# A token-embedding, state-space and low-rank layer on one core: another order of the last batch's output, two silus under one table, and more states of the third token block summed by ScalarE and GpSimd

## The chip, the core and the metric

The program runs on one core of a Trainium2 chip, in float32 throughout. The metric is the device time of one launch in microseconds (us). The engines are TensorE (PE in the profile; its weight loads are PEld), VectorE (DVE), ScalarE (ACT), GpSimd (POOL) and SyncE (SP, which only issues transfers).

## The reference, cut to what matters

The input is 8 sequences ("batches" below) of 512 tokens.

```python
h = einsum('c,cbsr,cdr->bsd', probs, E_in[:, x], W_out)      # embedding, 1024 wide
u = layernorm(h)
x, z = split(u @ in_proj_w)                                  # 2048 channels each
xc = silu(conv4(x) + conv_b)                                 # causal, along the tokens
dt_r, B, C = rmsnorms(x_proj_w @ xc)                         # 64, 16 and 16 wide
dt = softplus(dt_proj_w @ dt_r + dt_bias)
for t in tokens:                                             # 2048 channels x 16 states
    s[n] = exp(dt * A[n]) * s[n] + dt * B[n, t] * xc[:, t]
    ys[:, t] = sum over n of s[n] * C[n, t]
y = (ys + D * xc) * silu(z)
h = h + y @ out_proj_w                                       # the "O" products
v = layernorm(h)
out = h + v @ W + b + (low-rank part, chosen by a softmax of 4 scores)   # the "W" products
```

## The kernel before

Channels lie on the 128 partitions, in 16 tiles; a batch has 4 groups of 4 tiles. Its scan takes 64 **steps**: 4 groups times 16 states. In a step each of the group's 4 tiles gets one `exp` on ScalarE (`dA_ps`, two PSUM banks, L1642), one product on GpSimd (`dBx`, a ring of 6 buffers, L664) and one scan instruction over the 512 tokens on VectorE (`h_sb`, L1293). TensorE then turns the 4 tiles so that tokens lie on the partitions (`hT_ps`, two banks, L780), one **token block** `tb` of 128 tokens after another. There C is one number per partition, so VectorE multiplies and adds into `y_acc` in one instruction (L1113). For the fourth block (tb 3) ScalarE scales (`y_part`, L1453) and GpSimd adds (L584) instead, in 15 of 16 steps. For the third block (tb 2) ScalarE scales into `y_third` (L1461) and GpSimd adds (L603) in the steps that `THIRD` lists, 13 of 64; in the others VectorE does it. `by_vector` says which.

After a group's 16 states `y_acc` is turned back (`y_back`, L793), VectorE adds D times xc (L1124), GpSimd multiplies with silu(z) (L680), and the result `xcg` goes to `y_spill` in memory.

All else is laid beside the scan by hand. A step has 4 **slots**, a batch 256, and tables give the slot of each piece of work on each engine; every engine walks its own program in slot order and waits on semaphores. Iteration b scans batch b. "Behind" is the output of batch b-1: for each half `tp` of its tokens the O products from weights and spilled y (`w_ring` and `y_ring`, 4 buffers each, loaded by SyncE; L831), the layer norm, turned rows copied by ScalarE (`h2nT`, L1552), the scores, the W products (L867), the low-rank products (L888) and the store. "Ahead" is the input of batch b+1: the X tiles (L932) with their convolution on VectorE, a silu per pair of tiles (L1409), and the `x_proj` products `XP` (L957). The z tiles of batch b are made in it (L932, L1429), and `z_silu` runs silu over two tiles at a time: ScalarE loads the silu table, computes, and loads the exp table again (L1438, L1439). TensorE follows VectorE by a step: the turning of step s can start when the step's four scans are done.

Iteration 7 has no "ahead". Iteration 8 (the **tail**) has no scan: only the "behind" of batch 7, in the same order as beside a scan, for each half first all O products, then the norm, then all W products, in the two banks of `f_ps`.

Of the kernel before, what the change touches and what calls it, by code (L numbers as in the profile page):

```python
# [30 lines left out]
HALVES = ((0, 0), (1, 31))  # L31

O_SLOT = {4 * h + 38 * half + 4 * (kp + 1) + m: (tp, half, kp, m)
          for tp, h in HALVES for half in range(2) for kp in range(-1, 8) for m in range(4)}
T_SLOT = {4 * (h + 19) + j: (tp, j) for tp, h in HALVES for j in range(4)}
FL_SLOT = {4 * (h + 20) + m: (tp, m) for tp, h in HALVES for m in range(8)}
W_SLOT = {4 * (h + 22) + 18 * half + 4 * k + m: (tp, half, k, m)
          for tp, h in HALVES for half in range(2) for k in range(4) for m in range(4)}
RT_SLOT = {4 * (h + 24) + 3: tp for tp, h in HALVES}
LR_SLOT = {4 * (h + 26) + 18 * half: (tp, half) for tp, h in HALVES for half in range(2)}  # L40
# [57 lines left out]
def by_vector(S, tb):  # L100
# [1660 lines left out]
```

## Time and profile before

| | |
|---|---|
| time, median of 3 runs | 4527.73 us (4506.81 to 4531.11) |
| time of the profiled execution | 4522.16 us |
| its span, first to last instruction | 4520.4 us |
| first scan, and the first scan of batch 3 and of batch 7 | 165.8, 1729.9 and 3809.9 us |
| end of the last scan | 4298.6 us |
| VectorE, PE, GpSimd, ScalarE busy | 88%, 84%, 80%, 59% of the span |

The span starts with some 166 us of preparation, then come eight scans of about 520 us (the last one 489), and from 4298.6 us on the tail of 222 us. Busy shares are averages over these three parts, so the parts have to be read apart. In the views' rows on busy time the columns are the stretch, its us, then PE, PEld, DVE, ACT and POOL busy us (with instructions), the granted TensorE clock, the DMA engines' share and GB/s. "Idle before", in square brackets, is the time that an engine stood still just before an instruction, with what released it; on VectorE and GpSimd an instruction's own duration overlaps the next one's start, so that the distance from start to start is what one costs.

### The profile page before, as it was taken

The page shows a single profiled execution, that of the slowest core. Times are in us where ns is not written, and L with a number is a line of the kernel's source. Part 1 is how long each engine was busy: PE and PEld are TensorE (multiplying, and loading weights), DVE is VectorE, ACT ScalarE, POOL GpSimd, SP SyncE. Part 2 cuts the span into 40 slices and gives each one's busy share as a digit, 9 for nine tenths or more (in the row PEclk, how much of TensorE's full clock was granted, in tenths as well). Part 3 has the DMA queues.
Part 4 walks back from the last instruction along what each step waited for, and adds up shares of the span by engine and source line. Part 5 has one row for each costly group of instructions (what it writes and reads, how often), then busy time and mean ns, then how long its engine had stood idle before and what let it go on. Part 6 is the DMA issues. An engine that isn't in the chain of part 4 may idle for free.

```text
span 4520.4 us, 53121 instructions
## 1 busy us (share of the span) xinstructions
PE 3796.4 (84%) x15905; PEld 2165.2 (48%) x15905; DVE 3961.8 (88%) x4728; ACT 2671.4 (59%) x4006; POOL 3605.6 (80%) x3084
## 2 busy tenths in 40 slices
PE   7777668898898888888898988888888987978798
PEld 4444445454444544454454544444444544444444
DVE  2788999999999999999999999999999999989910
ACT  2466656666567666666666665666666665665500
POOL 0577889888898889888898888978888888989800
PEclk9788869999999999999999999999999999999999
DMA  5344335464454545454454545555454544544454
GB/s 176 106 143 141 94 104 169 139 192 147 160 182 160 159 152 170 149 181 150 153 189 148 172 141 181 162 168 161 141 171 144 189 146 150 185 144 152 137 164 148
DMA packets 368176, 702.75 MB, mean 155 GB/s; under 512 B 32289, under 2 KB 138929, under 8 KB 367762
## 3 DMA queue, kind: packets, MB, share of 16 engines
q1 hardware_dynamic: 226160, 434.79, 29.5%
q10 hardware_dynamic: 140194, 260.37, 18.0%
q0 software_dynamic: 1536, 4.20, 0.3%
q8 instruction: 129, 2.11, 0.2%
q14 instruction: 157, 1.29, 0.1%
HBM read 573.13 MB, written 126.10 MB: 155 GB/s over the span
## 4 chain that ended last, share of the span: by engine, by line
DVE 27%; PE 26%; POOL 21%; issue 19%; ACT 5%; DMA 1%; ACTq 0%; DVEq 0%; POOLq 0%; SPq 0%
POOL dBx L664 14%; DVE h_sb L1293 12%; DVE y_acc L1113 8%; PE f_ps L831 7%; PE hT_ps L780 6%; POOL y_acc L584 4%; PE f_ps L867 3%; PE m_ps L932 3%; PE f_ps L760 2%; ACT dA_ps L1642 2%; POOL y_acc L603 2%; ACT y_part L1453 1%; DVE xcg L1124 1%; PE x_ps L957 1%; DVE dt_sb L1131 1%
## 5 line engine op out<-in xcount | busy, mean ns | idle before, releaser
L664 POOL TENSOR_TENSOR dBx<-u_sb,b_row 128x512 f32<-128x512 f32 x2048 | 2562.9, 1274 | 338.0 <-DVE h_sb L1293 335.8
L1293 DVE TENSOR_TENSOR_SCAN h_sb<-dA_ps,dBx 128x512 f32<-128x512 f32 x2048 | 2458.8, 1212 | 153.5 <-ACT dA_ps L1642 81.4
L1642 ACT ACTIVATE dA_ps<-dt_sb,a_sb 128x512 f32<-128x512 f32 x2048 | 1405.2, 689 | 813.8 <-DVE h_sb L1293 785.7
L780 PE MATMUL hT_ps<-ident,h_sb 128*128 128x128 f32 x8192 | 1333.7, 290 | 459.5 <-DVE y_acc L1113 373.6
L780 PEld LDWEIGHTS hT_ps<-ident,h_sb 128*128 128x128 f32 x8192 | 1009.9, 149 | 1467.6 <-DVE y_acc L1113 564.6
L831 PE MATMUL f_ps<-w_ring,y_ring 128*128 128x512 f32 x2048 | 1048.2, 604 | 0.0
L1113 DVE SCALAR_TENSOR_TENSOR y_acc<-hT_ps,c_now,y_acc 128x512 f32<-128x512 f32 x1368 | 993.7, 726 | 52.4 <-PE hT_ps L780 48.7
L584 POOL TENSOR_TENSOR y_acc<-y_acc,y_part 128x512 f32<-128x512 f32 x448 | 571.5, 1276 | 197.3 <-ACT y_part L1453 197.3
L867 PE MATMUL f_ps<-w_ring,h2nT 128*128 128x512 f32 x1024 | 541.8, 621 | 26.7 <-DVE res L1165 26.7
L1453 ACT ACTIVATE y_part<-hT_ps,c_now 128x512 f32<-128x512 f32 x448 | 306.8, 685 | 237.3 <-PE hT_ps L780 235.3
L932 PE MATMUL m_ps<-lowT,m_ring 128*128 128x512 f32 x736 | 388.4, 654 | 47.0 <-DVE cz L1179 32.7
L831 PEld LDWEIGHTS f_ps<-w_ring,y_ring 128*128 128x128 f32 x2048 | 324.8, 194 | 61.2 <-issue 61.2
L932 PEld LDWEIGHTS m_ps<-lowT,m_ring 128*128 128x128 f32 x736 | 140.4, 206 | 211.2 <-issue 140.4
L867 PEld LDWEIGHTS f_ps<-w_ring,h2nT 128*128 128x128 f32 x1024 | 166.4, 199 | 58.9 <-issue 58.9
L957 PEld LDWEIGHTS x_ps<-wx_sb,cz 128*128 128x128 f32 x960 | 141.8, 192 | 97.3 <-issue 97.3
L680 POOL TENSOR_TENSOR xcg<-xcg,szg 128x512 f32<-128x512 f32 x128 | 160.1, 1273 | 13.4 <-DVE xcg L1124 8.5
L573 POOL TENSOR_TENSOR u_sb<-u_sb,dt_sb 128x512 f32<-128x512 f32 x128 | 160.5, 1277 | 12.6 <-DVE dt_sb L1131 12.6
L1176 DVE SCALAR_TENSOR_TENSOR cz<-m_ps,cw_sb,cz 128x511 f32<-128x511 f32 x224 | 165.4, 738 | 4.0
L820 PE MATMUL f_ps<-wout_sb,lowTb 128*128 128x512 f32 x256 | 142.3, 645 | 11.1 <-DVE res L1165 6.1
L1150 DVE BATCH_NORM_STATS2 stats<-res 128x6 f32<-128x512 f32 x64 | 40.5, 675 | 123.0 <-ACT res L1520 123.0
L957 PE MATMUL x_ps<-wx_sb,cz 128*128 128x96 f32 x960 | 138.3, 269 | 0.0
L793 PE MATMUL hT_ps<-ident,y_acc 128*128 128x128 f32 x512 | 85.4, 313 | 59.0 <-DVE y_acc L1113 47.2
(173 smaller groups left out, 3064.0 us busy)
## 6 DMA issues: line engine op xcount, KB each, us to landing
b_row<-b_rows ACTq DMA_DIRECT2D x512, 256.0 KB, 3.6
w_ring<-w_o SPq DMA_DIRECT2D x256, 512.0 KB, 3.9
y_ring<-y_spill SPq DMA_DIRECT2D x256, 256.0 KB, 4.6
w_ring<-w_f SPq DMA_DIRECT2D x128, 512.0 KB, 4.1
m_ring<-m_in SPq DMA_DIRECT2D x256, 128.0 KB, 4.3
u_sb<-xc_spill SPq DMA_DIRECT2D x32, 1024.0 KB, 8.1
xcg<-xc_spill SPq DMA_DIRECT2D x32, 1024.0 KB, 8.1
silu_z_spill<-z_st ACTq DMA_DIRECT2D x64, 512.0 KB, 3.0
```

The lines of the kernel that those rows point to most:

```text
L584: nc.gpsimd.tensor_tensor(y_acc[:, tb, :], y_acc[:, tb, :], y_part[:, S % 2, :], ALU.add).then_inc(part_added, 1)
L664: nc.gpsimd.tensor_tensor(dBx[:, (4 * S + i) % NX, :], u_sb[:, g % 2, i, :], b_row[:, s % 4, :], ALU.mult) \
L780: mm = nc.tensor.transpose(hT_ps[:, tb % 2, i * P:(i + 1) * P], h_sb[:, (4 * S + i) % NH, tb * P:(tb + 1) * P], ident[:, :])
L831: mm = nc.tensor.matmul(f_ps[:, tb, :], y_ring[:, j, i, tb * P:(tb + 1) * P], w_ring[:, jw, i * L:(i + 1) * L], start=False, stop=(kp == 7 ...
L867: mm = nc.tensor.matmul(f_ps[:, tb, :], h2nT[:, 2 * k + i, tb * P:(tb + 1) * P], w_ring[:, j, i * L:(i + 1) * L], start=(k == 0 and i == 0 ...
L932: mm = nc.tensor.matmul(bank, m_ring[:, j, k * P:(k + 1) * P], lowT[:, batch % 2, :, k, :], start=(k == 0), stop=(k == 1))
L957: mm = nc.tensor.matmul(x_ps[:, tb * E:(tb + 1) * E], pair_at(ba, q)[:, c % 2, tb * P:(tb + 1) * P], wx_sb[:, c, :], start=(c == 0 and tb ...
L1113: nc.vector.scalar_tensor_tensor(out=y_acc[:, tb, :], in0=hT_ps[:, tb % 2, :], scalar=c_now[:, tb, n:n + 1], in1=y_acc[:, tb, :], op0=ALU. ...
L1176: linked(conv_chain, base + j, nc.vector.scalar_tensor_tensor(out=row[:, j:L], in0=bank[:, 0:L - j], scalar=cw_sb[:, c, 3 - j:4 - j], in1= ...
L1293: nc.vector.tensor_tensor_scan(h_sb[:, (4 * S + i) % NH, :], dA_ps[:, i % 2, :], dBx[:, (4 * S + i) % NX, :], 0.0, ALU.mult, ALU.add).then ...
L1453: nc.scalar.activation(y_acc[:, tb, :] if n == 0 else y_part[:, S % 2, :], hT_ps[:, tb % 2, :], ACT.Copy, scale=c_now[:, tb, n:n + 1]).the ...
L1642: nc.scalar.activation(dA_ps[:, i % 2, :], dt_sb[:, g % 2, i, :], ACT.Exp, scale=a_sb[:, 4 * g + i, n:n + 1]).then_inc(exp_done, 1)
```

## The change

Four things change; the arithmetic stays.

- **The tail.** TensorE runs all eight PSUM banks in it, and the last group's y is taken from `xcg` in SBUF (and silu(z) from `z_st`), without the way through memory. Of batch 7's O products the embedding part and the first six tile pairs of the first token half, for both halves of the output columns (banks `f_ps`, then `m_ps` and `x_ps`) come in iteration 7, in slots 214 to 255 (`EARLY_SLOT`); there the "behind" of batch 6 is packed to 0.8 slots a product, with the second half starting at slot 106 instead of 124 (`BEHIND_LAST`), and eight z tiles have other slots (`Z_LAST`). The rest follows in an order of its own (`tail`) that puts O products of one half between the norm, the turning and the scores of the other.
- **Silus.** In iterations 1 to 7 the silus of z pairs 2 and 3 run together in slot 71, between one pair of table loads, instead of in slots 71 and 82. Two z tiles move (58 to 57, 65 to 62).
- **XP.** The fourth of the four `x_proj` product sets of a pair of tiles moves by one slot.
- **THIRD.** 22 of 64 states instead of 13: ScalarE and GpSimd sum the third token block in steps 18 to 25 and 41 too.

```diff
+BEHIND = Behind((0, 124), 1, (16, 16), (76, 83), (92, 95, 97, 99, 99, 105, 128), (104, 122), (109, 126),
+                ((42, 81), (49, 81)))
+BEHIND_LAST = Behind((0, 106), 0.8, (16, 14), (61, 68), (77, 80, 82, 84, 85, 91, 111), (89, 105), (94, 109),
+                     ((36, 66), (36, 66)))
+EARLY_F, EARLY_MX = 214, 236
+EARLY_SLOT = {}
+for p in range(28):
+    EARLY_SLOT.setdefault(EARLY_F + int(0.8 * p), []).append((0, 0, p // 4 - 1, p % 4))
+    EARLY_SLOT.setdefault(EARLY_MX + int(0.7 * p), []).append((0, 1, p // 4 - 1, p % 4))
-XP_SLOT = {4 * (29 + 2 * q) + m: (q, m) for q in range(8) for m in range(4)}
+XP_SLOT = {4 * (29 + 2 * q) + o: (q, m) for q in range(8) for m, o in enumerate((0, 1, 2, 4))}
-A_ZS = {7: 0, 24: 1, 71: 2, 82: 3, 100: 4, 111: 5, 225: 6, 235: 7}
+A_ZS = {7: (0,), 24: (1,), 71: (2, 3), 100: (4,), 111: (5,), 225: (6,), 235: (7,)}
-THIRD = (26, 27, 28, 29, 30, 33, 34, 35, 36, 37, 38, 39, 40)
+THIRD = (18, 19, 20, 21, 22, 23, 24, 25, 26, 27, 28, 29, 30, 33, 34, 35, 36, 37, 38, 39, 40, 41)
...
+            def tail():
+
+                tail_pairs(1, 0, range(1, 6))
+                for tp, half in ((0, 0), (0, 1), (1, 0)):
+                    tail_pairs(tp, half, (6, 7))
+                tail_pairs(1, 1, range(-1, 4))
+                tail_turn(0)
+                tail_pairs(1, 1, (4, 5))
+                tail_rank(0)
+                tail_pairs(1, 1, (6, 7))
+                for k in range(4):
+                    tail_dense(0, 0, k)
+                tail_mask_turned(0)
+                tail_low_rank(0, 0)
+                tail_dense(0, 1, 0)
+                tail_turn(1)
+                tail_dense(0, 1, 1)
+                tail_dense(0, 1, 2)
+                tail_rank(1)
+                tail_dense(0, 1, 3)
+                tail_low_rank(0, 1)
+                for k in range(4):
+                    tail_dense(1, 0, k)
+                tail_mask_turned(1)
+                tail_low_rank(1, 0)
+                for k in range(4):
+                    tail_dense(1, 1, k)
+                tail_low_rank(1, 1)
...
+            def z_silu(bz, pairs):
+
+                for q in pairs:
...
+                    nc.scalar.activation(z_st[:, q % 2, :, :], z_st[:, q % 2, :, :], ACT.Silu).then_inc(zsilu_done, 1)
                 nc.scalar.preload_act_table_set(EXP_LN_SET)
```

How this stands on the engines, at three places. First ScalarE in a middle iteration, from step 19 to 21, where the `h2nT` copies follow the turned rows. Before, the second silu (L1438, L1439) stands between the first copy (L1552) and the other three:

```order
L1453 ACTIVATE y_part<-hT_ps,c_now 128x512
L1642 ACTIVATE dA_ps<-dt_sb,a_sb 128x512
L1552 ACTIVATE h2nT<-f_ps 128x4x128
L1438 ACT_TABLE_LOAD
L1438 ACTIVATE z_st<-z_st 128x1024
L1439 ACT_TABLE_LOAD
L1441 DMA silu_z_spill<-z_st 128x2x512
L1642 ACTIVATE dA_ps<-dt_sb,a_sb 128x512
L1552 ACTIVATE h2nT<-f_ps 128x4x128
```

In the changed kernel (line numbers shift: the copy is L1830, the exp L1984) the same place reads

```order
L1738 ACTIVATE y_third<-hT_ps,c_now 128x512
L1984 ACTIVATE dA_ps<-dt_sb,a_sb 128x512
L1702 ACTIVATE z_st<-x_ps 128x512
L1730 ACTIVATE y_part<-hT_ps,c_now 128x512
L1984 ACTIVATE dA_ps<-dt_sb,a_sb 128x512
L1830 ACTIVATE h2nT<-f_ps 128x4x128
L1984 ACTIVATE dA_ps<-dt_sb,a_sb 128x512
L1830 ACTIVATE h2nT<-f_ps 128x4x128
```

so the copies are parted by one exp each, the silu is gone from here, and a scaling of the third block (`y_third`) has come in. Second, TensorE at the end of the last scan and the start of the tail. Before, after the last product of batch 6, ten turnings (4 each) stand alone, and batch 7 starts with its embedding products (L820):

```order
L780 MATMUL hT_ps<-ident,h_sb 128x128 x4
L888 MATMUL f_ps<-bt_sb,xmT 128x512 x2
L780 MATMUL hT_ps<-ident,h_sb 128x128 x40
L820 MATMUL f_ps<-wout_sb,lowTb 128x512
L780 MATMUL hT_ps<-ident,h_sb 128x128 x4
L820 MATMUL f_ps<-wout_sb,lowTb 128x512
L793 MATMUL hT_ps<-ident,y_acc 128x128 x8
```

Now (L888 turns the states, L901 turns y back, L1036 is an O product) batch 7's O products stand between the turnings, one or two at a time, down to the last step:

```order
L1036 MATMUL m_ps<-w_ring,y_ring 128x512
L888 MATMUL hT_ps<-ident,h_sb 128x128 x4
L1036 MATMUL x_ps<-w_ring,y_ring 128x512
L888 MATMUL hT_ps<-ident,h_sb 128x128 x4
L1036 MATMUL m_ps<-w_ring,y_ring 128x512
L1036 MATMUL x_ps<-w_ring,y_ring 128x512
L888 MATMUL hT_ps<-ident,h_sb 128x128 x12
L1017 MATMUL dA_ps<-wout_sb,lowTb 128x512 x4
L901 MATMUL hT_ps<-ident,y_acc 128x128 x8
L1036 MATMUL dA_ps<-w_ring,y_ring 128x512 x4
L901 MATMUL hT_ps<-ident,y_acc 128x128 x8
L1036 MATMUL dA_ps<-w_ring,y_ring 128x512 x20
```

Third, TensorE in the middle of the tail. Before, the turning (L842) and the scores (L854) of a half stand directly behind its last O product and ahead of its W products:

```order
L831 MATMUL f_ps<-w_ring,y_ring 128x512 x32
L820 MATMUL f_ps<-wout_sb,lowTb 128x512 x4
L831 MATMUL f_ps<-w_ring,y_ring 128x512 x32
L842 MATMUL f_ps<-ident,res 128x128 x16
L854 MATMUL x_ps<-ag_sb,h2nT 128x68 x16
L867 MATMUL f_ps<-w_ring,h2nT 128x512 x11
L878 MATMUL m_ps<-ident,xm 66x128 x2
L867 MATMUL f_ps<-w_ring,h2nT 128x512 x5
```

Now O products of the second half (into `hT_ps`) stand between the turning (L1055), the scores (L1068) and the W products (L1086) of the first, while the mask's turning (L1099) and the low-rank products that need its copy (L1107) follow each other:

```order
L1017 MATMUL hT_ps<-wout_sb,lowTb 128x512 x4
L1036 MATMUL hT_ps<-w_ring,y_ring 128x512 x16
L1055 MATMUL f_ps<-ident,res 128x128 x16
L1036 MATMUL hT_ps<-w_ring,y_ring 128x512 x8
L1068 MATMUL x_ps<-ag_sb,h2nT 128x68 x16
L1036 MATMUL hT_ps<-w_ring,xcg 128x512 x8
L1086 MATMUL f_ps<-w_ring,h2nT 128x512 x16
L1099 MATMUL m_ps<-ident,xm 66x128 x2
L1107 MATMUL f_ps<-bt_sb,xmT 128x512 x2
L1086 MATMUL dA_ps<-w_ring,h2nT 128x512 x4
```

What moved here: the tail holds 160 products of 512 columns where it held 216, since 56 stand in iteration 7.

## Rows read from the trace of the kernel before

**Rows 1.** Busy time by stretch: iteration 3, then the tail.

```profile
1730.00:2249.00 519.00, 447.88 (x1946) 257.64 (x1945) 493.88 (x591) 333.60 (x500) 450.78 (x384) 0.95 0.50 163
...
4299.00:4521.00 222.00, 205.30 (x568) 97.38 (x568) 23.64 (x66) 11.95 (x29) 8.59 (x17) 0.98 0.50 159
```

**Rows 2.** Timeline of PE in the tail: start us, us, instruction, xcount.

```profile
4309.08 27.63 PE L831 MATMUL f_ps<-w_ring,y_ring 128*128 128x512 f32 x64
```

**Rows 3.** Waits by pair, 4300 to 4520 us: total us, times, longest.

```profile
PE f_ps L867 <- DVE res L1165: 3.2, 2, 1.6
...
PE f_ps L842 <- ACT res L1520: 2.4, 2, 1.2
```

**Rows 4.** The page's DMA issues: xcount, KB each, median us to landing.

```profile
w_ring<-w_o SPq DMA_DIRECT2D x256, 512.0 KB, 3.9
```

**Rows 5.** Busy time, columns as in Rows 1: steps 53 to 63 of iteration 7.

```profile
4216.10:4298.60 82.50, 65.33 (x262) 36.97 (x262) 79.02 (x100) 43.54 (x63) 63.95 (x55) 0.86 0.42 134
```

**Rows 6.** Timeline of PE, step 36 of iteration 3: a turning, then an O product.

```profile
2027.98 0.60 PE L780 MATMUL hT_ps<-ident,h_sb 128*128 128x128 f32 x4
2028.42 1.02 PE L831 MATMUL f_ps<-w_ring,y_ring 128*128 128x512 f32 x2
```

**Rows 7.** Timeline of DVE, steps 38 and 39 of iteration 7 (`THIRD` steps).

```profile
4111.19 0.73 DVE L1113 SCALAR_TENSOR_TENSOR y_acc<-hT_ps,c_now,y_acc 128x512 f32<-128x512 f32 x1
4111.83 1.21 DVE L1293 TENSOR_TENSOR_SCAN h_sb<-dA_ps,dBx 128x512 f32<-128x512 f32 x1
4114.45 2.41 DVE L1293 TENSOR_TENSOR_SCAN h_sb<-dA_ps,dBx 128x512 f32<-128x512 f32 x2 [1.41 <-ACT dA_ps L1642]
```

**Rows 8.** Timeline of PE, steps 18 to 21 of iteration 3.

```profile
1869.67 1.88 PE L932 MATMUL m_ps<-lowT,m_ring 128*128 128x512 f32 x4
...
1884.56 1.11 PE L842 MATMUL f_ps<-ident,res 128*128 128x128 f32 x4 [3.80 <-ACT h2nT L1552]
1885.47 3.62 PE L932 MATMUL m_ps<-lowT,m_ring 128*128 128x512 f32 x4
```

**Rows 9.** Timeline of ACT, step 20 of iteration 3.

```profile
1879.64 1.28 ACT L1438 ACT_TABLE_LOAD   x1
1880.93 1.06 ACT L1438 ACTIVATE z_st<-z_st 128x1024 f32<-128x1024 f32 x1
...
1883.93 0.58 ACT L1552 ACTIVATE h2nT<-f_ps 128x512 f32<-128x512 f32 x1
```

**Rows 10.** Waits of DVE, steps 18 to 28 of iteration 3.

```profile
DVE y_acc L1113 <- PE hT_ps L780: 2.8, 1, 2.8
DVE h_sb L1293 <- ACT dA_ps L1642: 1.2, 1, 1.2
```

**Rows 11.** Timeline of POOL in the two steps of Rows 7.

```profile
4111.84 1.28 POOL L603 TENSOR_TENSOR y_acc<-y_acc,y_third 128x512 f32<-128x512 f32 x1
4113.07 1.28 POOL L584 TENSOR_TENSOR y_acc<-y_acc,y_part 128x512 f32<-128x512 f32 x1
...
4119.20 1.28 POOL L603 TENSOR_TENSOR y_acc<-y_acc,y_third 128x512 f32<-128x512 f32 x1
```

**Rows 12.** Timeline of ACT in the same two steps.

```profile
4113.15 0.69 ACT L1461 ACTIVATE y_third<-hT_ps,c_now 128x512 f32<-128x512 f32 x1 [2.92 <-POOL y_acc L603]
```

**Rows 13.** Busy time of steps 18 to 28 of iteration 3, columns as in Rows 1.

```profile
1863.10:1954.10 91.00, 75.03 (x329) 43.28 (x327) 85.12 (x111) 61.05 (x96) 74.68 (x66) 0.94 0.44 145
```

**Rows 14.** Waits of POOL in iteration 3, columns as in Rows 3.

```profile
POOL dBx L664 <- DVE h_sb L1293: 42.2, 53, 3.2
```

**Rows 15.** Timeline of PE a little earlier in step 36.

```profile
2025.82 0.58 PE L957 MATMUL x_ps<-wx_sb,cz 128*128 128x96 f32 x4
2026.24 1.91 PE L932 MATMUL m_ps<-lowT,m_ring 128*128 128x512 f32 x4
```

**Rows 16.** Timeline of ACT at the end of that step.

```profile
2028.68 0.69 ACT L1461 ACTIVATE y_third<-hT_ps,c_now 128x512 f32<-128x512 f32 x1 [1.39 <-PE hT_ps L780]
```

**Rows 17.** Waits of DVE, steps 33 to 42 of iteration 3.

```profile
DVE h_sb L1293 <- ACT dA_ps L1642: 4.4, 4, 1.4
```

More of the change, by code:

```diff
@@ L30 @@
 SLOTS = 4 * STEPS
[L31 to L38, printed above, removed]
@@ L42, with tail_count @@
+TAIL = ([("O", tp, half, kp) for tp, half in ((0, 0), (0, 1), (1, 0)) for kp in range(6)]
+        + [("O", tp, half, kp) for tp, half in ((0, 0), (0, 1), (1, 0)) for kp in (6, 7)]
+        + [("O", 1, 1, kp) for kp in range(8)]
+        + [("W", tp, half, k) for tp in range(2) for half in range(2) for k in range(4)])
+TAIL_Y = [at for at, row in enumerate(TAIL) if row[0] == "O" and row[3] < 6]
+def tail_count(kind, at):
+    return sum(row[0] == kind for row in TAIL[:at + 1])
 E1_SLOT, E2_SLOT, E3_SLOT = 6, (10, 13, 16, 19), 28
@@ L145, in __init__ @@
         self.scan = 0 <= b < nb
-        self.behind = 1 <= b <= nb
+        self.behind = 1 <= b < nb
+        self.last = b == nb - 1
+        self.tail = b == nb
+        self.side = BEHIND_LAST if self.last else BEHIND
         self.ahead = b < nb - 1
@@ L153, in z_tiles @@
         own = {slot: (self.b, tile) for slot, tile in Z_SLOT.items() if tile >= 4} if self.scan else {}
+        if self.last:
+            own = {slot: (self.b, tile) for slot, tile in Z_LAST.items()}
         if self.b == 0:
@@ L652, in step @@
                 G = GROUPS * it.b + g
-                if it.behind and not it.scan and s < 2:
+                if it.tail and s < 2:
                     add_parts(S)
@@ L666, in step @@
                 for slot in range(4 * s, 4 * s + 4):
[L667 to L668 removed]
+                    for tp in it.side.get("P_RS", slot) if it.behind else ():
+                        second_root(it.b - 1, tp)
                     if it.ahead and slot == P_E2:
@@ L696, in _ @@
             run(step)
+            for tp in range(2):
+                second_root(NB - 1, tp)
         @block.tensor
@@ L1025, in step @@
                     for half in range(2):
+                        if it.tail:
+                            tail_pairs(1, 0, (half - 1,))
                         y_back(it, s, half)
-                        if half == 0:
+                        if half == 0 and not it.tail:
                             fill_at(it, 4 * s)
@@ L1031, in step @@
                         states_transposed(it, s, tb)
-                    if tb or not back:
+                    if (tb or not back) and not it.tail:
                         fill_at(it, 4 * s + tb)
@@ L1089, in _ @@
             run(step)
+            tail()
         @block.vector
@@ L1649, in step @@
                     b_broadcast(it.b + 1, s + 3 - STEPS)
-                if n in (3, 5) and (it.scan if g else it.scan_before):
+                if n in (3, 5) and (it.scan if g else it.scan_before and not it.tail):
                     gp, p = (g - 1) % GROUPS, n // 2 - 1
```

453 lines of the change are left out of this document (345 added, 108 removed).

## The prediction, made before the changed kernel ran

> **What bounds the kernel now.** I read the busy time by stretch first, because the page's shares mix three parts [rows 1]. In a middle iteration VectorE is busy for 493.9 of 519 us: it is the bound, with 25 us of waits a batch, and TensorE (447.9) and GpSimd (450.8) are not far behind. In the tail VectorE has 23.6 of 222 us and TensorE 205: there TensorE is the bound, at a granted clock of 0.98, so a tail gets shorter by fewer products or fewer waits between them. Then I took the timelines of the steps that the change touches, and the waits by pair in them.
>
> **The tail.** One O product of 128x512 is two records in the trace; 64 records in 27.63 us make 0.86 us a product [rows 2]. The tail has 216 such products before and 160 after, by the rows of the order. Removed: 56 x 0.86 = 48.2 us. TensorE also waits in it for ScalarE's copy and VectorE's add: 3.2 + 2.4 = 5.6 us in the two pairs shown [rows 3]. In the new order products in other banks stand in these places, so I count the 5.6 as gone, and about 2.4 as new: twice the low-rank products directly follow the mask's turning and must wait for its copy, which I price by the 1.2 us of the wait for one copy [rows 3]. I leave a third pair of like size out against small waits of the new order. The last group's y is needed only 28 products into the tail, 24 us after the last scan; VectorE, which has 23.6 us of work in the whole tail [rows 1], and GpSimd have it done by then, and if not, TensorE waits for the rest of it. The first loads of the tail (512 KB of weights, 3.9 us from issue to landing [rows 4]) are issued as the early products free the ring, four ahead, so 4 x 4 x 0.86 = 13.8 us before use. Sum for the tail: -48.2 - 5.6 + 2.4 = **-51 us**. From both sides: -48 if no wait goes, -54 if none comes.
>
> **Iteration 7 pays for it.** The 56 early products need 48.2 us of TensorE in steps 53 to 63, which took 82.5 us with 65.3 us of TensorE busy before [rows 5]. Before, batch 6's products were there; now they are packed into the steps ahead. A step holds 5 products at 0.8 slots each, 4.3 us, and four turnings of 0.44 (from the start of one to the next product's [rows 6]), 1.8 us: 6.1 us. VectorE needs 4 scans of 1.13 and 3 sums of 0.64 us (start to start, from 4111.19 to 4111.83, and 2.41 for two scans with an overlap of 0.1 [rows 7]) = 6.4 us. So it fits, except where a z tile (1.88 us [rows 8]) comes on top: 8.0, that is 1.6 us too much in each of some eight of its 12 places (the others stand in the gaps between the O and W products): 13 us at most, less the 0.3 us to spare in each neighbouring step. I take +8 us, against the -6 of the next two edits, which this iteration shares: **+2 us**, between -6 and +25 (half of the early products unhidden). The 24 early loads go to SyncE's queue ahead of the load of `xcg` in step 62; each wait ahead of it is for a product some four products earlier, 3.4 us, so it is not late.
>
> **Silus.** In step 20 the second silu occupies ScalarE from 1879.64 to about 1883.3 us, and the remaining `h2nT` copies come behind it [rows 9]. TensorE, which needs the copied-out bank, stands for 3.80 us, and the z tile after that wait takes 3.62 us where one takes 1.88 otherwise [rows 8]: after the wait the array stood at the lower of its two levels, 1.2 GHz. VectorE then waits 2.8 us for turned states and 1.2 us for the exp [rows 10]. The merged silu removes both: 4.0 us a batch. Its own cost in step 17, one more 1.06 us activation [rows 9], lies beside VectorE's four gating instructions of the finished group and two sums; if that cover were too short, what is over would show as a wait for the exp, 1 us at most.
>
> **THIRD, steps 18 to 25.** Each moved sum takes 0.64 us from VectorE [rows 7] and gives GpSimd 4113.07 - 4111.84 = 1.23 us [rows 11], and ScalarE one scaling [rows 12], for which it has the room (333.6 of 519 us [rows 1]). In steps 18 to 28 of iteration 3, 91.0 us, VectorE is busy 85.1 and GpSimd 74.7 [rows 13]. Eight sums: VectorE 85.1 - 5.1 = 80.0, GpSimd 74.7 + 9.8 = 84.5. So **GpSimd becomes the longer one** here. How much of the excess shows depends on how far it may fall behind. It may run ahead by six `dBx` buffers, 6 x 1.23 = 7.4 us, and now it waits 42.2 us a batch for VectorE to free them [rows 14], so it enters the stretch nearly full. What running behind looks like, iteration 7 shows: GpSimd without a gap, 4119.20 - 4111.84 = 7.36 us a step [rows 11], ScalarE's scaling waiting 2.92 us for GpSimd's last sum (there is one buffer `y_third`) [rows 12], and the exp behind that scaling making VectorE wait 1.41 us [rows 7]. So the wait comes through ScalarE, before all buffers are used up; half of the lead, 3.7 us, is my estimate of what is free.
>
> With that GpSimd asks for 84.5 - 3.7 = 80.8 us, and VectorE for 80.0 plus the 91.0 - 85.1 - 4.0 = 1.9 us that it idles here for other reasons: 81.9 us is the least. At worst GpSimd has no lead to spend and keeps a quarter of the 16.3 us by which it idles here now: 84.5 + 4.1 = 88.6. Silu and THIRD together thus give between 9.1 and 2.4 us of the 91.0. I take 85, a gain of **6 us** in each of iterations 1 to 6: 36 us. In iteration 0 nothing is behind, so there is no such silu; of the 5.1 us I take 3, from 0 to 5. State 41 is summed beside a silu that occupies ScalarE for as long as the one above; what VectorE is spared (0.64 us) ScalarE gets, so I count 0; if the scaling's 0.69 us [rows 12] lay on the path alone, 0.69 a batch, 6 us.
>
> This is the place where a rule speaks against the change. The rows: a sum costs 1.23 us on GpSimd and 0.64 on VectorE, and still I count a gain, since VectorE is the bound and GpSimd waits. The Trainium skill, "GPSIMD Engine Reference", section "Engine selection", says to give elementwise work on two inputs to VectorE, because GpSimd is about twice as slow at it; the ratio of 1.9 agrees. Followed alone, it makes each of the 72 moves a loss of 0.59 us, 42 us; in place of THIRD's share of the gain (36 + 3 - 24 of silu = 15 us) that gives 4426 + 15 + 42 = 4483 us. I weigh it low, as it looks at an instruction and not at who waits; its strongest form is the third rival.
>
> **XP.** In step 36 a set of these products starts 0.42 us ahead of the X tile [rows 15], and the turning behind that tile is what ScalarE's scaling waits 1.39 us for [rows 16]; its delay goes on through the exp and the silu to VectorE, 4.4 us in four steps of a batch [rows 17]. Moving the set behind the turning takes up to 0.42 off each: 1.5 us a batch in iterations 1 to 6, 1 in iteration 0: **-10 us**, between 0 and -14. The step that it moves into holds no other set, so it has the room.
>
> **Sum.** -51 + 2 - 36 - 3 - 10 = -98 us against the profiled execution's 4522.2 us: 4424 us. That execution lies 5.6 us under the median of the three runs and well within them, so I set 4426 us.
>
> **Rivals.** Half a per cent of the time, 23 us, is what a measurement of this kernel can tell from no change.
>
> 1. GpSimd eats the middle: it and ScalarE's single `y_third` hold steps 18 to 43 so that iterations 0 to 6 gain neither silu nor THIRD. For it: 84.5 against 80.0 us, and the 1.41 us waits. Against: the 42.2 us that GpSimd waits now. 4426 + 39 = 4465 us.
> 2. The early products stretch iteration 7 by nearly all their 48 us, since each late turning stops VectorE. For it: 6.1 of 6.4 us a step. Against: TensorE's 65 of 82.5 us. 48 in place of the 8 taken: 4466 us.
> 3. Slower: each of the 72 added GpSimd instructions lands on the path in full, 72 x 1.23 = 89 us, and the silu and XP gains hide behind GpSimd: -51 + 8 + 89 = +46, 4570 us. It decides from 43 / 89, about half of each instruction on the path. Against: it needs GpSimd to be the bound in all of steps 18 to 43, where it idles for 16 us of the first 91 now [rows 13].
> 4. GpSimd's lead covers everything: the stretch falls to 81.9, 9.1 us a batch, iteration 0 gains 5, XP gives 14, iteration 7 gains 6: 4426 - 19 - 2 - 4 - 8 = 4393 us. Against: six buffers would have to cover all of the excess.
>
> **How the numbers follow.** The forecast 0.62, rival 1 0.16, rival 2 0.09, rival 3 0.04, rival 4 0.09. The first, second and fourth rivals end faster by over half a per cent too, so faster has 0.95, slower 0.03 (rival 3 can also end near zero) and same 0.02. The range from 4386 to 4472 us takes in the forecast with its unknowns, rival 4, and rivals 1 and 2 at their full price, and leaves out rival 3 and what is below rival 4.
>
> **What would show it.** In the profile after: the end of the last scan to the end of the span at about 171 us instead of 222, with TensorE busy nearly throughout; iteration 7 at 485 to 500 us; iterations 1 to 6 at 510 to 513 us instead of 519; no wait of about 3.8 us of TensorE for an `h2nT` copy in step 20; GpSimd nearly without gaps from step 21 to 27, and VectorE waiting there for ScalarE's exp, by 3 to 4 us in all. I am wrong if those waits reach 9 us, if iteration 7 passes 515 us, or if the tail's TensorE waits for weights.

## The result, and the profile after

The changed kernel takes 4472.84 us (median of 5 runs, 4470.62 to 4475.46), the kernel before, over five runs, 4518.78 us (4506.81 to 4531.11). The ratio is 0.9895, with a 95% interval of 0.9877 to 0.9914. It is faster, by 46 us where 98 were forecast; the time lies 0.8 us above the upper end of the stated range (4386 to 4472 us).

The two profiled executions differ by 46.7 us (4522.16 and 4475.46). From the starts of the first scan of each batch, that difference divides as follows:

| stretch | before, us | after, us | difference | forecast |
|---|---|---|---|---|
| up to the first scan | 165.8 | 164.8 | -1.0 | 0 |
| iteration 0 | 525.1 | 523.5 | -1.6 | -4 |
| iterations 1 to 6 | 3119.0 | 3117.8 | -1.2 | -45 |
| iteration 7 | 488.7 | 501.0 | +12.3 | +2 |
| tail | 221.8 | 166.6 | -55.2 | -51 |

So the tail gave what it should, iteration 7 cost more, and the six middle iterations, where the silus, the states and the x products were to give 45 us, gave nothing. First the busy time by stretch in the changed kernel: iteration 3, its steps 18 to 28, iteration 7, the tail (columns as in [rows 1]).

```profile
1730.82:2249.69 518.87, 446.86 (x1945) 258.84 (x1944) 494.53 (x583) 336.25 (x507) 461.43 (x393) 0.95 0.50 163
1867.55:1958.13 90.58, 75.75 (x329) 43.71 (x327) 84.11 (x104) 62.01 (x101) 83.97 (x74) 0.94 0.43 142
3806.11:4307.10 500.99, 438.76 (x1799) 245.05 (x1798) 450.25 (x516) 283.30 (x437) 445.49 (x371) 0.94 0.50 162
4307.10:4473.70 166.60, 158.31 (x470) 77.26 (x468) 23.97 (x66) 12.06 (x29) 8.57 (x17) 0.99 0.45 136
```

Read the second row against [rows 13]. GpSimd went from 74.7 to 84.0 us, as forecast (84.5). VectorE was to fall from 85.1 to 80.0, because it lost instructions (104 in place of 111), and it stands at 84.1: fewer instructions took nearly as long. The waits of VectorE and GpSimd in the same stretch (total, times, longest):

```profile
DVE h_sb L1554 <- PE hT_ps L888: 2.6, 4, 1.1
DVE y_acc L1367 <- PE hT_ps L888: 1.6, 1, 1.6
DVE h_sb L1554 <- ACT dA_ps L1984: 1.4, 2, 0.8
...
POOL dBx L766 <- DVE h_sb L1554: 5.8, 5, 3.2
```

VectorE does not wait for GpSimd or for ScalarE behind it: 1.4 us for the exp, 5.6 in all. The silu did its work; TensorE's timeline at the place of [rows 8]:

```profile
1884.08 0.66 PE L950 MATMUL f_ps<-ident,res 128*128 128x128 f32 x4 [1.06 <-ACT h2nT L1830]
...
1885.67 1.88 PE L1180 MATMUL m_ps<-lowT,m_ring 128*128 128x512 f32 x4
```

The wait of 3.80 us is 1.06, and the z tile after it runs at the higher level again (1.88 us instead of 3.62). Steps 20 and 21 together are 5.1 us shorter on the mean of iterations 1 to 6; steps 23 and 24 together are 5.0 us longer. There VectorE computes the routing of one token half: `scores` and `choose`, eighteen instructions of 2 to 64 columns. VectorE's lines of them in steps 18 to 28 of iteration 3, before (out, in, count, busy us, mean ns):

```profile
L1187 DVE TENSOR_TENSOR route<-fl_sb,rstd 128x8 f32<-128x8 f32 x1 | 2.0, 1971 | 0.0
...
L1210 DVE TENSOR_TENSOR route<-route 128x8 f32<-128x8 f32 x1 | 0.4, 440 | 0.0
...
L1189 DVE TENSOR_TENSOR route<-route,gb_sb 128x8 f32<-128x8 f32 x1 | 0.2, 168 | 0.0
L1192 DVE TENSOR_TENSOR route<-route 128x8 f32<-128x8 f32 x1 | 0.2, 168 | 0.0
```

and the same four in the changed kernel (L1448 is the multiply by `rstd2`, L1450 the bias, L1453 the subtraction of the largest score, L1471 the product with the inverse sum), with one reduction of the same 8 columns beside them:

```profile
L1471 DVE TENSOR_TENSOR route<-route 128x8 f32<-128x8 f32 x1 | 3.1, 3148 | 0.0
...
L1448 DVE TENSOR_TENSOR route<-fl_sb,rstd 128x8 f32<-128x8 f32 x1 | 1.3, 1318 | 0.0
...
L1450 DVE TENSOR_TENSOR route<-route,gb_sb 128x8 f32<-128x8 f32 x1 | 1.2, 1186 | 0.0
L1453 DVE TENSOR_TENSOR route<-route 128x8 f32<-128x8 f32 x1 | 1.0, 990 | 0.0
...
L1472 DVE TENSOR_REDUCE route<-route 128x2 f32<-128x8 f32 x1 | 0.2, 161 | 0.0
```

Four instructions on 8 columns took 2.7 us before and 6.6 now; the profile counts that as busy, so no list of waits shows it. What ends them is seen when the timelines of VectorE and GpSimd are laid side by side (start us, us):

```profile
1909.62 1.32 DVE L1448 TENSOR_TENSOR route<-fl_sb,rstd 128x8 f32<-128x8 f32 x1
1910.97 1.19 DVE L1450 TENSOR_TENSOR route<-route,gb_sb 128x8 f32<-128x8 f32 x1
...
1912.39 0.99 DVE L1453 TENSOR_TENSOR route<-route 128x8 f32<-128x8 f32 x1
...
1920.05 3.15 DVE L1471 TENSOR_TENSOR route<-route 128x8 f32<-128x8 f32 x1
```

```profile
1909.64 1.27 POOL L705 TENSOR_TENSOR y_acc<-y_acc,y_third 128x512 f32<-128x512 f32 x1
1910.86 1.27 POOL L686 TENSOR_TENSOR y_acc<-y_acc,y_part 128x512 f32<-128x512 f32 x1
1912.09 4.95 POOL L766 TENSOR_TENSOR dBx<-u_sb,b_row 128x512 f32<-128x512 f32 x4
...
1919.45 3.73 POOL L766 TENSOR_TENSOR dBx<-u_sb,b_row 128x512 f32<-128x512 f32 x3
1926.33 1.27 POOL L766 TENSOR_TENSOR dBx<-u_sb,b_row 128x512 f32<-128x512 f32 x1 [3.16 <-DVE h_sb L1554]
```

L1448 ends at 1910.94, where GpSimd's first sum ends (1910.91); L1450 at 1912.16, where its second ends (1912.13); L1471 at 1923.20, where three products end (1923.18) and GpSimd runs out of work for 3.16 us. Each of these VectorE instructions reads two operands from SBUF; the scans and sums beside them, which go on undisturbed, have one in PSUM.

One more line behaves like this: `c_now`, the copy of 64 columns of C once a batch in step 1. All eight of them before, then after (as above: count, busy us, mean ns):

```profile
L1305 DVE COPY c_now<-bcn 128x64 f32<-128x64 f32 x8 | 15.6, 1952 | 0.0
```

```profile
L1566 DVE COPY c_now<-bcn 128x64 f32<-128x64 f32 x8 | 20.5, 2566 | 0.0
```

The whole trace of the changed kernel says the same. Of the routing's instructions on two SBUF operands and these copies, 50 begin while GpSimd is working. All 50 take long (0.42 to 6.20 us), and each ends 0.02 to 0.06 us behind the end of a GpSimd instruction. The other 166 begin while GpSimd stands still, and none takes more than 0.22 us.

### The profile page after: what moved, and what is told of

Its sections match the earlier page's. It is cut to its first block, busy times and chain, and to the rows that moved or that the text cites. A ratio compares the mean times of both kernels' runs of the same rounds, so it can differ in the third digit from the quotient of the medians.

```text
span 4473.7 us, 53229 instructions
## 1 busy us (share of the span) xinstructions
PE 3779.0 (84%) x15905; PEld 2172.4 (49%) x15905; DVE 3952.5 (88%) x4656; ACT 2695.1 (60%) x4064; POOL 3690.9 (83%) x3156
## 4 chain that ended last, share of the span: by engine, by line
PE 29%; DVE 26%; POOL 19%; issue 18%; ACT 6%; DMA 1%; ACTq 1%; DVEq 0%; POOLq 0%; SPq 0%
POOL dBx L766 12%; DVE h_sb L1554 12%; PE hT_ps L888 8%; DVE y_acc L1367 7%; PE f_ps L939 6%; POOL y_acc L686 3%; PE m_ps L1180 3%; POOL y_acc L705 2%; PE f_ps L975 2%; ACT dA_ps L1984 2%; PE f_ps L868 2%; ACT y_part L1730 1%; DVE xcg L1378 1%; PE x_ps L1205 1%; PE m_ps L914 1%
## 5 line engine op out<-in xcount | busy, mean ns | idle before, releaser
L1984 ACT ACTIVATE dA_ps<-dt_sb,a_sb 128x512 f32<-128x512 f32 x2048 | 1405.0, 689 | 766.1 <-DVE h_sb L1554 740.0
L888 PE MATMUL hT_ps<-ident,h_sb 128*128 128x128 f32 x8192 | 1331.1, 290 | 444.2 <-DVE y_acc L1367 312.1
L888 PEld LDWEIGHTS hT_ps<-ident,h_sb 128*128 128x128 f32 x8192 | 1009.5, 149 | 1410.7 <-DVE y_acc L1367 555.2
L1367 DVE SCALAR_TENSOR_TENSOR y_acc<-hT_ps,c_now,y_acc 128x512 f32<-128x512 f32 x1296 | 939.4, 725 | 38.1 <-PE hT_ps L888 34.7
L939 PE MATMUL f_ps<-w_ring,y_ring 128*128 128x512 f32 x1792 | 938.6, 609 | 0.0
L975 PE MATMUL f_ps<-w_ring,h2nT 128*128 128x512 f32 x896 | 478.0, 618 | 23.0 <-DVE res L1423 23.0
L1180 PE MATMUL m_ps<-lowT,m_ring 128*128 128x512 f32 x736 | 374.9, 634 | 50.8 <-DVE cz L1437 36.0
L939 PEld LDWEIGHTS f_ps<-w_ring,y_ring 128*128 128x128 f32 x1792 | 280.6, 196 | 12.6 <-issue 12.6
L705 POOL TENSOR_TENSOR y_acc<-y_acc,y_third 128x512 f32<-128x512 f32 x176 | 223.9, 1272 | 1.1 <-ACT y_third L1738 1.1
L1738 ACT ACTIVATE y_third<-hT_ps,c_now 128x512 f32<-128x512 f32 x176 | 120.0, 682 | 140.2 <-PE hT_ps L888 82.2
L675 POOL TENSOR_TENSOR u_sb<-u_sb,dt_sb 128x512 f32<-128x512 f32 x128 | 160.5, 1278 | 12.6 <-DVE dt_sb L1385 12.6
L975 PEld LDWEIGHTS f_ps<-w_ring,h2nT 128*128 128x128 f32 x896 | 142.4, 199 | 31.6 <-issue 31.6
L901 PE MATMUL hT_ps<-ident,y_acc 128*128 128x128 f32 x512 | 87.1, 318 | 67.6 <-DVE y_acc L1367 54.5
```

The lines of the kernel that those rows point to most:

```text
L705: nc.gpsimd.tensor_tensor(y_acc[:, tb, :], y_acc[:, tb, :], y_third[:, :], ALU.add).then_inc(third_added, 1)
L888: mm = nc.tensor.transpose(hT_ps[:, tb % 2, i * P:(i + 1) * P], h_sb[:, (4 * S + i) % NH, tb * P:(tb + 1) * P], ident[:, :])
L939: mm = nc.tensor.matmul(f_ps[:, tb, :], y_ring[:, j, i, tb * P:(tb + 1) * P], w_ring[:, jw, i * L:(i + 1) * L], start=False, stop=(kp == 7 ...
L975: mm = nc.tensor.matmul(f_ps[:, tb, :], h2nT[:, 2 * k + i, tb * P:(tb + 1) * P], w_ring[:, j, i * L:(i + 1) * L], start=(k == 0 and i == 0 ...
L1180: mm = nc.tensor.matmul(bank, m_ring[:, j, k * P:(k + 1) * P], lowT[:, batch % 2, :, k, :], start=(k == 0), stop=(k == 1))
L1367: nc.vector.scalar_tensor_tensor(out=y_acc[:, tb, :], in0=hT_ps[:, tb % 2, :], scalar=c_now[:, tb, n:n + 1], in1=y_acc[:, tb, :], op0=ALU. ...
```

## The experiments

Theory 1: short VectorE operations that read two operands in SBUF (and this copy) are held while GpSimd, which also reads SBUF, is working, and the nine states that `THIRD` adds leave GpSimd no gap where the routing stands. Theory 2: GpSimd itself is the bound of steps 21 to 27, so that VectorE would otherwise only wait longer. The runs were made in three sets, with the kernel before beside each: its median is 4515.7 us for the first four runs below, 4510.8 for yield, cnow_reduce and the two runs one_operand_third13 and one_operand_silus_apart, and 4520.1 for the rest. Each ratio is against the kernel before of its own set, with its 95% interval in square brackets. A difference of medians from the changed kernel can be off by such a shift, so the difference by the ratios stands beside it where the two part. The diffs are against the changed kernel, unless said otherwise.

**one_operand.** Eight lines of the program (the text below counts ten), thirteen instructions for a token half, are replaced like this one, the addition of the bias:

```diff
-                linked(sh_chain, base + 2, nc.vector.tensor_tensor(route[:, 0, :, :], route[:, 0, :, :], gb_sb[:, 0:HB, :],
-                                                                   ALU.add))
+                linked(sh_chain, base + 2, nc.vector.tensor_reduce(route[:, 0, :, :], route[:, 0, :, :].unsqueeze(3), AX.X, ALU.max))
```

> The changed kernel, with every operation of scores and choose that reads two SBUF operands (ten lines: the multiply by rstd2, the bias, the subtraction, the product with the inverse, top times inv, the comparison, the mask's products and the four pieces of xm) replaced by a reduction over a last axis of length 1, which reads one operand of the same size, with the same semaphores. It leaves out the arithmetic of these ten lines, so the routing's values are not the reference's; the count and the size of the operations stay. Theory 1 (VectorE's operations on two SBUF operands are held while GpSimd adds, and the nine new additions make GpSimd gapless just where they stand): the first pass of an iteration falls from 6.6 us for its four 128x8 lines to 0.7, the second from 2.4 to 0.7; if all of that is on the path, some 7 us in each of seven iterations, 4425 us, and with part of it given to waits for GpSimd 4425 to 4450. Theory 2 (GpSimd itself is the bound of steps 21 to 27, and the long operations only fill time in which VectorE would wait for it): VectorE waits instead, 4465 to 4475 us.

Measured: 4414.3 us (4413.6 to 4418.4), 0.9776 of before [0.9753, 0.9798], 58 us below the changed kernel (54 by the ratios). Steps 18 to 28 of iteration 3, and two of the lines there:

```profile
1837.39:1922.72 85.33, 73.47 (x329) 41.90 (x327) 78.07 (x104) 61.81 (x101) 83.94 (x74) 0.98 0.46 151
```

```profile
L1468 DVE TENSOR_REDUCE route<-route 128x8 f32<-128x8 f32 x1 | 0.2, 161 | 0.0
...
L1448 DVE TENSOR_REDUCE route<-fl_sb 128x8 f32<-128x8 f32 x1 | 0.1, 149 | 0.0
```

The same number of instructions of the same size on each engine; VectorE falls by 6.0 us, GpSimd stays, and the stretch takes 85.3 us. Theory 2, which had 4465 to 4475 us, falls. The time is 11 us below theory 1's lowest; `c_now`, which this edit does not touch, takes 10.7 us here instead of 20.5, and theory 1 had not counted that. The prediction had 85 us for the stretch too, but that the two agree is partly luck: it had kept the 2 us of holds that the four lines have in the kernel before, and this run takes those out as well.

**third13.**

```diff
-THIRD = (18, 19, 20, 21, 22, 23, 24, 25, 26, 27, 28, 29, 30, 33, 34, 35, 36, 37, 38, 39, 40, 41)
+THIRD = (26, 27, 28, 29, 30, 33, 34, 35, 36, 37, 38, 39, 40)
```

> The changed kernel with the third block's 13 states as before; tail, silus and x products stay changed. Theory 1: the first pass's four lines fall from 6.6 back to about 2.7 us, nine additions of 0.64 us return to VectorE in steps 18 to 25, where only some of them lay on the path, and the silus' 4 us stay gained: iterations 1 to 6 at 513 to 517 us instead of 519, in all 4440 to 4465 us, so that the nine states cost time as they are. Theory 2: the additions taken off VectorE are what shortened steps 20 and 21, and they come back: iterations 1 to 6 at 521 to 524 us, 4485 to 4500 us.

Measured: 4449.4 us (4442.7 to 4460.3), 0.9853 [0.9831, 0.9875]. The four lines take 2.2 us in iteration 3, and step 23 takes 8.8 us on the mean of iterations 1 to 6 instead of 12.2. So the nine states, as they stand, make the kernel 23 us slower (19 by the ratios).

**silus_apart.**

```diff
-A_ZS = {7: (0,), 24: (1,), 71: (2, 3), 100: (4,), 111: (5,), 225: (6,), 235: (7,)}
+A_ZS = {7: (0,), 24: (1,), 71: (2,), 82: (3,), 100: (4,), 111: (5,), 225: (6,), 235: (7,)}
```

> The changed kernel with the silus of the second and third pair of z tiles apart again (slots 71 and 82), all else as changed. Theory 1: step 20 is again held by the table loads and the late copy of h2nT, iterations 1 to 6 longer by 3 to 5 us each, about 4492 to 4500 us, unless the wait lets GpSimd catch up and the routing's long operations shrink by as much, which gives 4473 to 4480 us. Theory 2 (the silus were hidden): within 3 us of 4473.

Measured: 4485.0 us with a wide spread (4462.8 to 4497.8), 0.9921 [0.989, 0.9952], an interval that overlaps that of the changed kernel. In the profile steps 20 and 21 are 5.7 us longer, and steps 23 and 24 are 3.3 us shorter: the wait lets GpSimd work off its lag, and the routing is held less. The time lies between the two that theory 1 gave, and the value of the merging cannot be read from this run alone.

**before_third22.** The kernel before, with the longer list of states alone.

> The kernel before with the 22 states alone. Theory 1: VectorE is relieved of nine additions in steps 18 to 25, but GpSimd gets gapless there and the first pass's four lines grow from 2.7 to 5 or 7 us: iterations 1 to 6 within 2 us of 519, 4505 to 4525 us. Theory 2: the relief is worth up to 5 us in each iteration, 4480 to 4490 us.

Measured: 4527.5 us (4517.9 to 4542.0), 1.0024 [1.0008, 1.0041]: no gain, if anything a loss of 12 us. The multiply by `rstd2` takes 3.2 us in iteration 3 instead of 2.0. Theory 2's 4480 to 4490 is excluded; theory 1 had up to 4525.

**yield.** GpSimd pauses where the routing is due; nothing else changes and the arithmetic is whole.

```diff
+                        for tp in it.side.get("V_SC", 4 * s + i - 4) if it.behind else ():
+                            pool.wait_ge(shifted, 2 * (it.b - 1) + tp + 1)
                         if i == 3:
                             add_third(S - 3)
                             add_parts(S)
+                        for tp in it.side.get("V_CH", 4 * s + i - 4) if it.behind else ():
+                            pool.wait_ge(routed, 2 * (it.b - 1) + tp + 1)
                         ge(pool, scan_done, 4 * S + i + 1 - NX)
```

> The changed kernel, whole and with its full arithmetic, where GpSimd waits four states after the place of scores until they are done, and four states after the place of choose until the mask and xm are written; in the changed kernel's trace GpSimd stands there when VectorE comes to them. Theory 1 (two SBUF operands against GpSimd's additions): the ten lines fall to about 0.17 us each in the passes where GpSimd comes to its wait first, VectorE gains 4 to 6 us in each iteration, GpSimd loses at most 3.7 us and has six states of dBx to give them back: 4415 to 4445 us. Rival (GpSimd is the bound there): every microsecond of its pause is lost, 4475 to 4500 us.

Measured: 4425.5 us (4415.3 to 4437.4), 0.9809 [0.9787, 0.983]. GpSimd's pauses in iteration 3 and VectorE's multiply and choice there:

```profile
1888.06 1.26 POOL L705 TENSOR_TENSOR y_acc<-y_acc,y_third 128x512 f32<-128x512 f32 x1 [0.77 <-DVE route L1457]
...
1899.35 1.27 POOL L770 TENSOR_TENSOR dBx<-u_sb,b_row 128x512 f32<-128x512 f32 x1 [1.43 <-DVE xm L1485]
```

```profile
1887.23 0.16 DVE L1452 TENSOR_TENSOR route<-fl_sb,rstd 128x8 f32<-128x8 f32 x1
...
1896.41 0.32 DVE L1475 TENSOR_TENSOR route<-route 128x8 f32<-128x8 f32 x1
...
1897.16 0.79 DVE L1478 TENSOR_TENSOR route<-route 128x2 f32<-128x2 f32 x1
```

GpSimd's products end at 1887.30 and its next sum starts at 1888.06; the same two-operand instructions of `scores` take 0.16 to 0.17 us there. Where GpSimd came late to its pause (its sum ran until 1897.92), two are still held, 0.32 and 0.79. Over the whole program the five lines that are held at times (the four, and top times inverse, L1474 in the changed kernel) went from 68.1 us to 23.4, by 44.7. `c_now` fell beside them, from 20.5 to 6.0 us, so VectorE is held for some 59 us less, and the time is 47 us shorter (39 by the ratios). What the pauses themselves cost cannot be told from this run.

**cnow_reduce.**

```diff
-                    nc.vector.tensor_copy(c_now[:, :, :], bcn[:, :, R + 1 + N:E + 1]).then_inc(c_copied, 1)
+                    nc.vector.tensor_reduce(c_now[:, :, :], bcn[:, :, R + 1 + N:E + 1].unsqueeze(3), AX.X, ALU.max).then_inc(c_copied, 1)
```

> The changed kernel, whole, where c_now is copied from bcn by a reduction over a last axis of length 1 instead of a copy of 128x64; the same values. In the changed kernel the eight copies take 20.5 us in all, 0.80 to 4.49 us each, although they read a single SBUF operand. If the copy is held by GpSimd as the operations on two operands are, and a reduction is not: some 0.25 us each, 18 us of VectorE, of which 8 to 18 are on the path: 4455 to 4465 us. If its length has another cause (a late operand, the length of the copy itself), the reduction takes as long: 4470 to 4476 us.

Measured: 4457.6 us (4447.6 to 4466.1), 0.9887 [0.9867, 0.9907], 15 us below the changed kernel's own median but only 4 by the ratios, whose intervals overlap: what the copy is worth to the whole kernel is not shown. The line itself leaves no doubt:

```profile
L1566 DVE TENSOR_REDUCE c_now<-bcn 128x64 f32<-128x64 f32 x8 | 1.7, 212 | 0.0
```

The copy was held too, although it reads one operand; a reduction of the same 64 columns at the same place is not.

**one_operand_third13** is one_operand with the 13 states.

> As one_operand (the arithmetic of the ten routing lines left out), with the third block's 13 states: what the nine states are worth where nothing is held in the routing. By the prediction's terms (nine additions of 0.64 us off VectorE, 2.4 to 9.1 us of an iteration with the silus' 4): 2 to 5 us in each of six iterations, so 4425 to 4445 us beside one_operand's 4414. Rival (the states were never worth anything, since GpSimd waits in their place): 4408 to 4420 us.

Measured: 4410.9 us (4406.3 to 4417.1), 0.9782 [0.9765, 0.9799], against 4414.3 (0.9776) with 22. The rival holds: with nothing held in the routing, the nine states are worth nothing that can be told. VectorE loses nine sums, and the middle stretch (86.2 us on the mean of iterations 1 to 6 with 13 states, 85.3 with 22) gives 0.9 us, of which nothing is left at the end of the iteration.

**one_operand_silus_apart** is one_operand with the edit of silus_apart.

> As one_operand (the arithmetic of the ten routing lines left out), with the silus of the second and third pair apart again: what the merging is worth where nothing is held in the routing. By the prediction's term, 4.0 us in each of six iterations: 4434 to 4444 us beside one_operand's 4414. Rival (VectorE's wait there is hidden by GpSimd's lag): 4414 to 4422 us.

Measured: 4436.9 us (4428.9 to 4440.2), 0.983 [0.9813, 0.9847]: the merging is worth 22.6 us (24 by the ratios), as the prediction had it (4.0 us in each of six iterations). TensorE's wait for the `h2nT` copy is back, 3.79 us in iteration 3.

**xp_as_before.**

```diff
-XP_SLOT = {4 * (29 + 2 * q) + o: (q, m) for q in range(8) for m, o in enumerate((0, 1, 2, 4))}
+XP_SLOT = {4 * (29 + 2 * q) + m: (q, m) for q in range(8) for m in range(4)}
```

> The changed kernel with the x products in their old slots, four in a row. By the prediction's term (0.3 to 0.45 us in steps 35, 37, 39 and 41 of each iteration, 10 us in all, 0 to 14): 4479 to 4484 us. Rival (the spreading is hidden, or the held copies and routing take it): 4470 to 4476 us.

Measured: 4485.4 us (4472.9 to 4494.9), 0.9921 [0.9897, 0.9945]. The medians are 12.6 us apart, with overlapping intervals. The steps agree with the term: 35, 37 and 39 are longer by 0.33 us each and 41 by 0.45 on the mean of iterations 1 to 6.

**z13_earlier.** Iteration 7 loses 12.3 us. The held routing lines are 5.7 longer (its two passes: 5.2 us before, 10.9 after). Step 50 is 6.1 longer, 12.9 us instead of 6.8; TensorE's clock, TensorE and VectorE there, in the changed kernel:

```profile
4190.00:4206.00 16.00, 12.30 (x36) 7.64 (x37) 11.24 (x14) 3.16 (x6) 13.60 (x12) 0.57 0.27 94
```

```profile
4190.07 0.66 PE L888 MATMUL hT_ps<-ident,h_sb 128*128 128x128 f32 x4 [1.12 <-DVE y_acc L1367]
4193.61 3.93 PE L901 MATMUL hT_ps<-ident,y_acc 128*128 128x128 f32 x16 [2.88 <-DVE y_acc L1367]
4198.28 1.94 PE L888 MATMUL hT_ps<-ident,h_sb 128*128 128x128 f32 x8 [0.75 <-DVE xcg L1378]
4200.02 3.62 PE L996 MATMUL f_ps<-bt_sb,xmT 66*128 66x512 f32 x4
4203.43 2.86 PE L1180 MATMUL m_ps<-lowT,m_ring 128*128 128x512 f32 x4
```

```profile
4206.77 0.75 DVE L1358 TENSOR_SCALAR y_acc<-hT_ps,c_now 128x512 f32<-128x512 f32 x1 [4.62 <-PE hT_ps L888]
```

From 4190 to 4206 us the granted clock is 0.57, so TensorE is mostly at the lower level, 1.2 GHz; from 4188 to 4200 us the packed table leaves it only turnings, with 4.75 us of waits between them. Two sets of products then stand in front of the next turning, the first at that level throughout (3.62 us), the second for a part (2.86).

```diff
-Z_LAST = {46: 4, 51: 5, 56: 6, 60: 7, 70: 8, 78: 9, 81: 10, 94: 11, 187: 12, 195: 13, 199: 14, 205: 15}
+Z_LAST = {46: 4, 51: 5, 56: 6, 60: 7, 70: 8, 78: 9, 81: 10, 94: 11, 187: 12, 192: 13, 199: 14, 205: 15}
```

> The changed kernel with z tile 13 of the last iteration in slot 192 instead of 195, so that it no longer stands with four products of f_ps in one slot just ahead of a state's turnings, and fills a stretch in which TensorE only turns. If the 6.5 us that step 50 of iteration 7 lost come from that queue and from the clock that fell before it: step 50 at 7 to 10 us instead of 12.9, iteration 7 at 496 to 499 us instead of 501, in all 4467 to 4471 us. Rival (the clock falls there whatever the tile does, and the wait moves to step 49): within 2 us of the changed kernel.

Measured: 4468.5 us (4456.5 to 4480.2), 0.9895 [0.9869, 0.992]: the time can't be told from the changed kernel's. In the profiled execution iteration 7 takes 494.3 us instead of 501.0 and step 50 takes 8.5, with these products at the higher level:

```profile
4185.64 1.88 PE L996 MATMUL f_ps<-bt_sb,xmT 66*128 66x512 f32 x4
```

**all_13 and all_22.** Both pauses of yield, the reduction of cnow_reduce and the tile of z13_earlier together, with 13 and with 22 states.

> The changed kernel, whole, with GpSimd's two pauses of yield, the reduction of cnow_reduce, z tile 13 in slot 192 and 13 states. If the gains add up and the nine states are worth nothing: yield's 4425 less 12 to 15 for c_now, less 0 to 4 for the tile, and within 5 us of all_22: 4405 to 4415 us. Rival (yield and cnow_reduce cure the same stretch of waiting, step 1, since c_now was short in yield already): 4418 to 4428 us.

> As all_13, with the 22 states. If nothing is held any more and GpSimd is the bound of steps 21 to 27: within 5 us of all_13. If the nine states are worth the prediction's 2 us or more an iteration once nothing is held: 10 to 20 us below all_13. If they still cost, since GpSimd comes too late to its pauses with them: 5 to 20 us above.

Measured: all_13 4410.9 us (4406.7 to 4421.2), 0.9768 [0.9744, 0.9792]; all_22 4407.7 us (4398.6 to 4412.4), 0.9753 [0.973, 0.9777]. Both do the whole arithmetic and beat both kernels: all_22 by 2.5% against before and by 65 us against the changed kernel. The two cannot be told apart, and their iterations 1 to 6 take the same 3057.0 us in the profiles, so with most of the holds gone (the five lines take 17.7 and 23.5 us) the nine states neither help nor hurt. In all_22 step 50 of iteration 7 took 12.2 us again, with those products at the lower level (3.62 us): the moved tile is no sure cure.

## Why the prediction was half right

- **Tail: right.** Forecast 171 us, measured 166.6; TensorE waits there 1.4 us in two waits for the copied mask and 0.8 us in three others, none of them for weights. Its busy time fell by 47.0 us, where 48.2 were forecast, and its idle time by 8.4 instead of 3.2. What the sum had left out are the waits ahead of the embedding products in the old order, 2.4 us for ScalarE's copy and 1.5 for VectorE's add, which are gone as well.
- **Silus: right, and given back.** The term was 24 us; where the routing is not held, undoing it costs 22.6.
- **XP: right in size**, 0.33 to 0.45 us a step; in the time alone it is not clear of noise.
- **THIRD: the step that failed.** The prediction said "VectorE 85.1 - 5.1 = 80.0, GpSimd 74.7 + 9.8 = 84.5" and let the longer one, less GpSimd's lead, set the end. GpSimd's number came out. VectorE's did not, since an instruction's length was taken as its own, whatever GpSimd does beside it. Filling GpSimd's gaps made the routing lines longer: over the whole program the routing's four lines and top times inverse went from 36.2 to 68.1 us, and with 13 states (third13) they take 38.5. The states were to gain 15 us; third13 shows that they lose 23 (19 by the ratios), so this term alone is off by 34 to 38 of the 47 us between forecast and result. The 15 us were wrong without holds too: there 13 and 22 states lie within 3.4 us of each other, with overlapping intervals. The copy `c_now` also grew, from 15.6 to 20.5 us, but the states are not what did it: it takes 21.1 us with 13 of them (third13) and 11.0 in the kernel before with 22.
- **Iteration 7: mis-sized**, +12.3 in place of +2, within the stated -6 to +25. The early products were not what hurt: steps 53 to 63, which hold them, took 77.7 us instead of 82.5. The held routing is 5.7 us longer, and without it (one_operand) the iteration takes 496.0 us. Step 50 is 6.1 us longer, with the clock at the lower level behind a stretch with only turnings; the rest cancels. z13_earlier took most of the 6.1 away, all_22 brought it back, so what decides it stays open.
- **Iteration 0**: -1.6 for -4, within the bounds given.
- **Rivals 1 and 2** (4465 and 4466 us) came near in time and are wrong in their mechanisms. Rival 1's effect is there, since iterations 0 to 6 gained only 2.8 us, but not its path: VectorE hardly waited for ScalarE's exp (1.4 us in the stretch where 3 to 4 were expected), and iteration 7 grew by 12 us, not by 48.
- **What was overlooked.** The prediction weighed a rule of the Trainium skill on the cost of an instruction on GpSimd and left out the one that bears. The trace of before had shown it: 1971 ns for 8 columns at L1187 in a middle iteration, 168 at L1189. The Trainium skill, "SBUF — State Buffer", section "Who interferes with whom", says that a VectorE instruction with two SBUF inputs contends with a GpSimd one that reads SBUF, that a copy can contend as well where its operands allow a mode that takes both ports, and that a reduction does not. The runs agree on all three: 0.17 us with GpSimd still and up to 6.2 us beside it for the first, up to 4.49 us for the copy, 0.21 for the reduction in its place. In which mode the copy ran, no run shows.

What stays open is why some holds end at a boundary between two GpSimd instructions (L1448, L1450 and L1453 above) and others only when GpSimd runs dry (L1471, three products on end); and why `c_now` takes from 0.80 to 4.49 us from batch to batch. No run took that apart.

## What to carry to other kernels

When work is moved to GpSimd to relieve VectorE, look for VectorE's short operations on two SBUF operands, and for its copies, in the stretch that GpSimd will fill: compare each one's longest duration with its shortest in the same trace. A hold is counted as busy time and appears in no list of waits; the giveaway is a tiny instruction whose end falls on the end of one of GpSimd's. Two cures worked here: a pause of GpSimd at the place where those operations stand, and a reduction over a last axis of one in place of a copy. With both, and the moved tile (all_22), the kernel takes 4407.7 us, no more than one_operand without the routing's arithmetic (4414.3), so they cannot cost much.

## What the runs showed of the hardware

- An instruction on 128x8 on VectorE took from 0.17 to 6.2 us in the changed kernel, by what GpSimd did beside it: all 50 of those two-operand instructions and copies that began while GpSimd worked were held, and none of the 166 that began while it stood still.
- A copy of 128x64 from SBUF to SBUF took from 0.30 us (in yield) to 4.50 us (in third13); the reduction that replaces it 0.21 on the mean.
- The holds grew as GpSimd idled less in steps 18 to 28 of iteration 3: it idles 12.2 us with 13 states, 9.1 with 22 states and the silus apart, and 6.6 with 22 states, and the four routing lines of the first pass take 2.2, 4.2 and 6.6 us. It is no rule: in the kernel before it idles 16.3 us, and they take 2.7, and where a pause of GpSimd is placed at the routing (yield) it idles 3.4 us and they take 0.8.
